# Expert weights split into halves in the attention loop, and all routing entries fetched by one indirect DMA

**Profile.** One profiled execution on the slowest core, in us unless ns is written; L12 is line 12 of the kernel. 1 busy time (PEld: TensorE's weight loads), 2 busy tenths in 40 slices (PEclk: granted clock), 3 DMA queues, 4 the chain that ended last, 5 costly groups with the idle time before them and its releaser, 6 DMA issues. The chain is left out here.

```text
span 2309.4 us, 45170 instructions
## 1 busy us (share of the span) xinstructions
PE 1840.4 (80%) x14318; PEld 1256.2 (54%) x14318; DVE 1267.4 (55%) x3102; ACT 917.5 (40%) x1535; POOL 886.1 (38%) x947
## 2 busy tenths in 40 slices
PE   5547778778787887878756588878399999999997
PEld 2223333333333433333323466767389999999997
DVE  1245555555555555555544377676266666666665
ACT  1214433434434344444423244434144444444443
POOL 1211123231232312332222123666645665566664
PEclk7769987987879888789955798998799999999999
DMA  2330232311322113332020323323022222333222
GB/s 101 71 65 21 47 67 67 60 33 41 66 67 60 39 35 66 67 60 50 22 36 29 104 92 120 100 91 128 19 47 48 46 50 48 48 48 50 48 45 43
DMA packets 119282, 135.38 MB, mean 59 GB/s; under 512 B 20174, under 2 KB 108496, under 8 KB 116784
## 3 DMA queue, kind: packets, MB, share of 16 engines
q1 hardware_dynamic: 89872, 104.64, 17.6%
q0 software_dynamic: 29344, 29.88, 8.2%
HBM read 86.54 MB, written 47.89 MB: 58 GB/s over the span
## 5 line engine op out<-in xcount | busy, mean ns | idle before, releaser
L573 ACT ACTIVATE PR<-SC 98x784 f32<-98x784 f32 x256 | 211.1, 824 | 401.7 <-PE SC L887 398.3
L1092 ACT ACTIVATE H<-hp,B1E 128x256 f32<-128x256 f32 x448 | 212.4, 474 | 341.3 <-PE hp L1320 338.8
L725 DVE TENSOR_REDUCE MX<-SC 98x4 f32<-98x784 f32 x256 | 249.4, 974 | 139.6 <-PE SC L887 139.3
L1180 DVE TENSOR_TENSOR HL<-H,HH 128x256 f16<-128x256 f32 x648 | 302.2, 466 | 22.4
L1320 PE MATMUL hp<-XT,W1H 128*128 128x256 f16 x1792 | 296.5, 273 | 0.0
L1330 PE MATMUL yp<-W2H,HH 128*128 x896 | 244.2, 273 | 0.0
L1330 PE MATMUL yp<-W2L,HH 128*128 x896 | 244.2, 273 | 0.0
L1330 PE MATMUL yp<-W2H,HL 128*128 x896 | 244.2, 273 | 0.0
L1320 PE MATMUL hp<-XT,W1L 128*128 128x256 f16 x896 | 244.2, 273 | 0.0
L1178 DVE CAST HH<-H 128x256 f16<-128x256 f32 x648 | 214.5, 331 | 25.8 <-ACT H L1092 25.8
L1270 POOL DMA_INDIRECT out<-Y,DEST x112 | 186.8, 1668 | 38.1 <-POOL NOUGHT L1232 23.5
(11 more groups left out here) (185 smaller groups left out, 3544.7 us busy)
## 6 DMA issues: line engine op xcount, KB each, us to landing
FL<-in_filt SPq DMA_DIRECT2D x16, 588.0 KB, 7.5
QS<-split_d SPq DMA_DIRECT2D x96, 98.0 KB, 4.9
KS<-split_d SPq DMA_DIRECT2D x96, 98.0 KB, 6.3
W1R<-in_w SPq DMA_DIRECT2D x8, 1024.0 KB
W2R<-in_w SPq DMA_DIRECT2D x8, 1024.0 KB
ROWS<-rows_t SPq DMA_DIRECT2D x25, 256.0 KB, 2.8
T<-t_d SPq DMA_DIRECT2D x25, 256.0 KB
out<-Y SPq DMA_DIRECT2D x25, 256.0 KB, 2.2
```

Source lines behind the costliest of these rows:

```text
L573: nc.scalar.activation(PR[s % 4].rearrange("p h i n -> p h (i n)"), SC[0][0:TT, :, 0:NT], ACT.Exp, scale=HD ** -0.5).then_inc(ex_done, 1)
L725: nc.vector.tensor_reduce(MX[:, 0:2, 2 * pp:2 * pp + 2, combo], SC[1][0:TT, :, 0:NT].rearrange("p h (i n) -> p h i n", i=2), AX.X, ALU.max ...
L1092: nc.scalar.activation(H[f % 4][:], hp[f % 4][:, 0:SLOTS], ACT.Gelu, bias=bias[:, f:f + 1], scale=1.0 / WSCALE).then_inc(gelu_done, 1)
L1180: nc.vector.tensor_tensor(HL[:, f, :], H[f % 4][:], HH[:, f, :], ALU.subtract).then_inc(hl_done, 1)
```

**Timings so far.**

- median of 3 runs: 2295.93 us (2291.19 to 2312.09)
- profiled execution: 2311.18 us, span 2309.4 us
- granted TensorE clock, mean: 0.873
- TensorE / VectorE / ScalarE / GpSimd busy: 80% / 55% / 40% / 38%
- attention loop: to about 1290 us
- first turn of a shared tile: 1290.2 us
- first matmul with routed weights W1H: 1685.4 us
- last matmul with W1H: 2291.4 us

**Reference program.**

```python
x = x5 + gelu(conv(irfft(rfft(x5) * wc)))            # over channels
t = tokens(x)                                        # 32 x 196 x 256
q, k = layernorm(q), layernorm(k)                    # 16 heads of 16
t = t + softmax(q @ k.T / 4) @ v @ w_proj + b_proj   # from _ln_t(t) @ w_qkv
xt = _ln_t(t)
scores = softmax(xt @ gate_w.T); top-2 of 8 experts
for e in range(8):
    out += we[:, None] * (gelu(xt @ w1[e].T + b1[e]) @ w2[e].T + b2[e])
out += gelu(xt @ sw1.T + sb1) @ sw2.T + sb2          # F = 1024
t = t + out
```

**Change tried.** The eight experts' weights are now cut into 64 pieces of 128 x 512. In each of the 16 pairs of the attention loop, four pieces are loaded (SyncE, rounds 0, 4, 8, 12), scaled and rounded (ScalarE, one round later), their remainder formed (VectorE, two rounds later), and both halves stored to DRAM (SyncE, three rounds later). Under the shared tiles the halves are only loaded. The entries of an expert lie in groups of 128 in DRAM, with a new pitch; one indirect DMA fetches 114 groups into 114 partitions, and two transposes on TensorE at tile 3 turn them, with two copies to WALL and TOKEN. The steps that work out places move from tile 2 to tile 0, and become fewer. The core of the diff:

```diff
-CAP = TOK
+CAPG = 50
+CAP = CAPG * P
 NTOP = ROUTED + 1
 T_LOW, T_TILE, T_STEP = 0, NE * NE, NE * NE + NTOP
-T_POS = T_STEP + MAX_TILES
-T_SPARE, T_CAP = T_POS + 2, T_POS + 3
-T_TOKEN = T_CAP + NE
-N_TAB = T_TOKEN + 1
+T_HALF = T_STEP + MAX_TILES
+T_TWO, T_CAP = T_HALF + 1, T_HALF + 2
+N_TAB = T_CAP + NE
+NH = 2 * NTOP
+GROUPS = 464
+FILL_ROWS = GROUPS // 4
+WCH = 512
...
-    entry_d = nc.dram_tensor("entry_d", [NE * CAP + P, 2], F32).ap()
+    entry_d = nc.dram_tensor("entry_d", [GROUPS * P, 2], F32).ap()
+    ws_d = nc.dram_tensor("ws_d", [NE, 2, 2, P, CT * FF], F16).ap()
...
-        FILL = sb("FILL", [P, 2 * NE * CAP // P])
-        FILLT = sb("FILLT", [P, 2])
+        FILL = sb("FILL", [P, C])
+        WC = sb("WC", [P, WCH])
+        WCH_H, WCH_L = sb("WCH_H", [P, WCH], F16), sb("WCH_L", [P, WCH], F16)
...
-                sp.wait_ge(fill_set, 3)
-                sp.dma_start(entry_d[0:NE * CAP].rearrange("(p n) c -> p (n c)", p=P), FILL[:]).then_inc(fill_out, 16)
-                sp.dma_start(entry_d[NE * CAP:], FILLT[:]).then_inc(fill_out, 16)
+                sp.wait_ge(fill_set, 1)
+                for n in range(4):
+                    sp.dma_start(entry_d[n * FILL_ROWS * P:(n + 1) * FILL_ROWS * P].rearrange("(p s) c -> p (s c)", s=P),
+                                 tab[0:FILL_ROWS, N_TAB:]).then_inc(fill_out, 16)
...
-            schedule(sp, front, lambda r, j, u: None, lambda s, j, u: None, centre, lambda i, j, u: None, post,
-                     shared_weights)
-            sp.wait_ge(fill_out, 4 * 16)
+            def rounds(s, j, u):
+
+                k, step = divmod(s, 4)
+                done = count(8 * j + 4 * u + k)
+                if s < STEPS and step == 0:
+                    wait(sp, wc_lo, done)
+                    sp.dma_start(WC[:], (w1, w2)[u][part(j)].rearrange("o p k f -> p (o k f)" )[:, part(k, WCH)]).then_inc(wc_in, 16)
+                if step == 3:
+                    sp.wait_ge(wc_lo, count(8 * j + 4 * u + k + 1))
+                    for h, v in enumerate((WCH_H, WCH_L)):
+                        sp.dma_start(ws_d[part(j), u, h].rearrange("o p n -> p (o n)")[:, part(k, WCH)], v[:]).then_inc(wc_out, 16)
+
+            schedule(sp, front, rounds, lambda s, j, u: None, centre, lambda i, j, u: None, post, shared_weights)
+            sp.wait_ge(wc_out, PAIRS * 8 * 16)
+            sp.wait_ge(fill_out, 6 * 16)
...
                 if s % 4 == 2 and 6 <= s < STEPS:
                     inverse(a, (s - 6) // 4)
+                if s % 4 == 1:
+                    n = 4 * a + s // 4
+                    act.wait_ge(wc_in, 16 * (n + 1))
+                    wait(act, wc_out, 32 * n)
+                    nc.scalar.mul(WCH_H[:], WC[:], WSCALE).then_inc(wc_hi, 1)
...
                 if s % 4 == 3 and s > 4:
                     quarter(a, s // 4 - 1)
+                if s % 4 == 2:
+                    n = 4 * a + s // 4
+                    dve.wait_ge(wc_hi, n + 1)
+                    nc.vector.scalar_tensor_tensor(out=WCH_L[:], in0=WC[:], scalar=WSCALE, in1=WCH_H[:],
+                                                   op0=ALU.mult, op1=ALU.subtract).then_inc(wc_lo, 1)
...
-        ENTRIES = sb("ENTRIES", [P, NTOP, 2, 2])
+        ENTRIES = sb("ENTRIES", [NH, P, 2])
+        WALL = sb("WALL", [P, NTOP, 2])
...
-                free = count(2 * x)
-                wait(sp, w_lo, free)
-                sp.dma_start(WR[0][:], w1[x].rearrange("p k f -> p (k f)")).then_inc(w_in, 16)
-                sp.dma_start(WR[1][:], w2[x].rearrange("p f c -> p (f c)")).then_inc(w_in, 16)
+                for k, w in enumerate((W1H, W1L, W2H, W2L)):
+                    sp.dma_start(w[:, part(x, WN)], ws_d[part(x), k // 2, k % 2].rearrange("o p n -> p (o n)")).then_inc(w_in, 16)
...
-            def weights(x):
-                for k in range(2):
-                    act.wait_ge(w_in, 32 * (x + 1))
-                    nc.scalar.mul(WR[k][:], WR[k][:], WSCALE).then_inc(w_scaled, 1)
...
+                done(ts(PASTH[:], ENDS[:, 0:NE - 1], tab(T_TWO, 1), None, ALU.is_le))
+                done(ts(STEPH[:], NTILES[:, 0:NE - 1], -2.0, float(CAPG), ALU.mult, ALU.add))
+                done(tt(STEPH[:], STEPH[:], PASTH[:], ALU.mult))
+                done(red(ROWH[:], STEPH[:], AX.X, ALU.add))
+                done(ts(IDX[:], ROWH[:], tab(T_HALF, 1), None, ALU.add))
...
-            def weights(x):
-                for k, w in enumerate((W1H, W2H)):
-                    dve.wait_ge(w_scaled, 2 * x + k + 1)
-                    at = part(x, WN)
-                    nc.vector.tensor_scalar(w[:, at], WR[k][:], 1.0, None, ALU.mult).then_inc(w_hi, 1)
...
-                if isinstance(n, int) and n == 2:
+                if isinstance(n, int) and n == 0:
                     places()
+                if isinstance(n, int) and n == TURN_AT:
+                    dve.wait_ge(entries_turned, 1)
+                    nc.vector.tensor_copy(WALL[:].rearrange("p n s -> p (n s)"), hp[0][:, 0:NH]).then_inc(tokens_set, 1)
+                    nc.vector.tensor_copy(TOKEN[:].rearrange("p n s -> p (n s)"), hp[1][:, 0:NH]).then_inc(tokens_set, 1)
...
-                    dve.wait_ge(entries_in, 2 * NTOP * 16)
-                    nc.vector.tensor_copy(TOKEN[:], ENTRIES[:, :, :, 1:2].rearrange("p n s o -> p n (s o)")).then_inc(tokens_set, 1)
...
-            def weights(x):
-                for k, (h, l) in enumerate(((W1H, W1L), (W2H, W2L))):
-                    pool.wait_ge(w_hi, 2 * x + k + 1)
-                    at = part(x, WN)
-                    nc.gpsimd.tensor_tensor(l[:, at], WR[k][:], h[:, at], ALU.subtract).then_inc(w_lo, 1)
-
-            def entries(at):
-
-                gate(at // 19, (placed, 23))
-                for k in range(at, at + 19):
-                    nc.gpsimd.indirect_dma_start(ENTRIES[:, k // 2, k % 2, :], None, entry_d,
-                                                 bass.IndirectOffsetOnAxis(ap=IDX[:, k // 2, k % 2:k % 2 + 1], axis=0)
-                                                 ).then_inc(entries_in, 16)
+            def entries():
+
+                gate(0, (placed, PLACED))
+                nc.gpsimd.indirect_dma_start(ENTRIES[:].rearrange("q s c -> q (s c)"), None,
+                                             entry_d.rearrange("(g s) c -> g (s c)", s=P),
+                                             bass.IndirectOffsetOnAxis(ap=IDX[0:NH, :], axis=0)).then_inc(entries_in, 16)
...
-            for x in range(NE):
-                weights(x)
-                if x > 1:
-                    entries(19 * (x - 2))
-            pool.wait_ge(tokens_set, 1)
+            entries()
+            pool.wait_ge(tokens_set, 2)
...
+                if isinstance(n, int) and n == TURN_AT:
+                    pe.wait_ge(entries_in, 16)
+                    pe.wait_ge(gelu_done, FT * n)
+                    for c in range(2):
+                        mm = nc.tensor.transpose(hp[c][:, 0:NH], ENTRIES[:, :, c:c + 1].rearrange("q s o -> q (s o)"),
+                                                 keep.IDF[0:NH, 0:NH])
+                    mm.then_inc(entries_turned, 1)
+                    pe.wait_ge(tokens_set, 2)
                 network(n, 0 if last(n) else m + u, u, keep.S1H, keep.S1L, keep.S2H, keep.S2L,
                         lambda c, size: slice(c, c + size), 0 if last(n) else None)
                 if last(n):
-                    pe.wait_ge(w_lo, 2 * NE)
+                    pe.wait_ge(w_in, 4 * NE * 16)
```

More of the change, by code:

```diff
@@ L63, in build @@
         keep = Kept(whole, nc)
-        attention(nc, keep, entry_d, rows_t, t2_d, x, filt, cst, conv_wT, conv_b, wqkT, bqk, qk_sb, wv, bv, wp, bp,
+        attention(nc, keep, entry_d, ws_d, rows_t, t2_d, x, filt, cst, conv_wT, conv_b, wqkT, bqk, qk_sb, wv, bv, wp, bp,
                   gate, w1, w2, tab, token_row)
-        experts(nc, keep, entry_d, rows_t, t2_d, w1, b1, w2, b2, out)
+        experts(nc, keep, entry_d, ws_d, rows_t, t2_d, b1, b2, out)
 class Kept:
@@ L76, in __init__ @@
         self.IDH = sb("IDH", [P, P], F16)
+        self.IDF = sb("IDF", [P, P])
         self.S1H, self.S1L = sb("S1H", [P, WN], F16), sb("S1L", [P, WN], F16)
@@ L100, in ring, with attention @@
     return slice(slot * size, (slot + 1) * size) if isinstance(slot, int) else bass.ds(slot * size, size)
-def attention(nc, keep, entry_d, rows_t, t2_d, x, filt, cst, conv_wT, conv_b, wqkT, bqk, qk_sb, wv, bv, wp, bp,
+def attention(nc, keep, entry_d, ws_d, rows_t, t2_d, x, filt, cst, conv_wT, conv_b, wqkT, bqk, qk_sb, wv, bv, wp, bp,
               gate_w, w1, w2, tab, token_row):
@@ L221, in attention @@
         sw_in, sw_scaled, sw_hi, sw_lo = sem("sw_in"), sem("sw_scaled"), sem("sw_hi"), sem("sw_lo")
+        wc_in, wc_hi, wc_lo, wc_out = sem("wc_in"), sem("wc_hi"), sem("wc_lo"), sem("wc_out")
         logits_out, counts_out = sem("logits_out"), sem("counts_out")
@@ L283, in _ @@
                              (QKS[:], qk_sb), (WV[:], wv), (WP[:], wp), (BP[:], bp), (GW[:], gate_w),
```

(59 more changed lines are left out.)

**Effect.** Change in run time: +3.5%.

| | before | after |
|---|---|---|
| median of 4 runs | 2293.56 us | 2380.68 us (2377.34 to 2392.83) |
| ratio of the times | | 1.0351, 95% interval 1.0302 to 1.04 |
| profiled span | 2309.4 us | 2379.9 us |
| granted TensorE clock, mean | 0.873 | 0.852 |
| attention stage (to the first turn of a shared tile) | 1290.2 us | 1466.2 us |

The change is slower by 3.5%. The two halves of it pull apart: the attention stage grew by 176.0 us, the shared stage shrank by 105.3, and the routed stage did not move. The profiled execution of before took 2311.18 us, against a median of 2293.56, so the two traces show 71 of the 87 us between the medians; the other 16 are not in them, and the runs of before alone reach from 2288.59 to 2312.09 us.

What follows compares the result with a forecast made beforehand. The prediction held that TensorE does not limit every shared tile and that ScalarE would stall for pieces in the attention loop: 2296 - 114 + 126 + 28 = 2336, shaded to 2330 us, range 2255 to 2385.

Steps and rivals of the forecast that it cites:

- The stall: Attention loop, first piece behind twelve QS and KS loads: 12.5 us, 9 remaining after absorbed waits; fourteen pairs, 126 us.
- The 64 small operations: Attention loop, scaling and remainder of pieces: 0.5 us ScalarE, 0.6 VectorE each, half costing time, 25 to 30 us.
- the forecast's sum: Whole kernel: 2296 - 114 + 126 + 28 = 2336 us, shaded to 2330 for later TensorE work during the stall.
- The shared stage: 25 shared tiles: 395 us falls towards 25 times 11.05, 276, plus some 5 for transposes and a wait; gain about 114.
- The way to the other side: Attention loop: first piece lands with loads in flight, small operations fill idle time; 5 us per pair, 2252 us; faster 0.23.

**Why the prediction was off in size, point by point.**

**The main cause of the measured outcome.** The changed kernel is slower because ScalarE waits once in each of 14 of the 16 pairs of images, in round 1 of the attention loop, for a piece of weights that SyncE asks for behind twelve loads of queries and keys. This wait is 13.6 us long on average (176.2 us over 13 pairs), and these 13 pairs are 13.2 us longer each, 171 of the 176.0 us by which the attention stage grew. With each piece asked for one round earlier, so that the first one of a pair is asked for in the last round of the pair before, ahead of the twelve loads, and everything else as in the change, the kernel took 2202.77 us, against 2310.63 for the kernel before beside it, and the pair's mean period went from 84.93 back to 72.58 us, against 72.55 before. With nothing but that load and that wait put into the kernel before, it took 2464.16 us, against the same 2310.63.

**The direction and where the loss comes from: right.** Slower was forecast, at 2330 us with a range of 2255 to 2385; the time, 2380.68, lies just inside the range's upper end, and the loss of 87 us is more than twice the 34 forecast. The step that failed is the share of the stall that was to be absorbed: 9 us per pair were to remain, and 13.2 did.

**The stall.** It was put at 12.5 us, with 3.5 absorbed (2.3 us in which the engines waited for a result F, and 1.0 for the keys KS) and 9 left. Its length was nearly right: the exponential of round 2 moved from 4.09 us behind the pair's first one (585.76 less 581.67) to 17.61 (580.92 less 563.31), 13.5 us later. The first part was indeed absorbed, for the exponential of round 3 was late by 11.1 us (19.21 against 8.13). But the next one was late by 13.6 us again (25.95 against 12.31). What had been left out is the clock: TensorE had stood idle for 11.62 us, the granted clock was 0.50 (1.2 GHz) from 580 to 590 us, and two groups of matmuls ahead of that exponential took 2.83 and 2.96 us where they had taken 1.55 and 2.07. So the lower clock took back what the slack had given. The wait of 1.0 us for KS is gone too, but nothing came of it: the exponential behind it follows straight on ScalarE's own work in both traces, and it was late by 13.8 us (32.91 against 19.16). Over the 13 pairs TensorE's busy time grew by 37 us, 2.9 per pair, at a mean granted clock of 0.79 instead of 0.86. The stage grew by 176 us, 12.6 for each of the 14 waits, where 126 were forecast. The Trainium skill describes this in "TensorE: Matmul & The Clock Gate", section "HAM oscillation — how this bites in real kernels": a DMA wait in each pass of a loop lets the clock fall, and each next pass starts with the slow one. In the pair shown the trace agrees with that, with 0.50 granted behind the 11.62 us.

**The 64 small operations: wrong, and in the other direction.** They were to cost 28 us, said to be half of their own time; half of 64 times 1.1 us would have been 35. A piece takes ScalarE 0.62 us and VectorE 0.68, and with the stall away the period is within 0.12 us of that without pieces: both engines spend much of the loop waiting for TensorE's scores, and the work fell into these waits. The 33 MB of added traffic (135 to 169 MB) cost nothing that shows either. This error hid 28 of the 50 us by which the stall was undersized: 50 less 28, plus 9 from the shared stage, are the 31 us by which the 71 us between the two traces exceed the 40 of the forecast's sum.

**The shared stage: right to within 9 us.** 276 us for 25 tiles plus 5 for the turning of entries was forecast, and 289.9 was measured; the gain was 105 us instead of 114. The floor of 11.05 us per tile was taken from one undisturbed pair of tiles. In the kernel after, nearly all tiles take 10.9 to 11.6 us; three are longer. In the tile where the entries are turned, 13.2 us, TensorE waited 1.9 us for the copy to TOKEN. A turn later on waited 2.02 us for its rows, which were in flight beside the weights' halves; its tile took 13.1 us, and the next 12.9 at a granted clock of 0.66 in its first part (1580 to 1585 us). With the entries' half of the change alone the stage shrank by 38.3 us, which leaves 67.0 for the splitting of the weights. Before, the 8 tiles with weights to split took 18.3 to 19.9 us each (from one copy to XT on ScalarE to the next), against 11.05 for an undisturbed one.

**The way to the other side** was that the first piece lands with the loads in flight, that only 5 us per pair are lost, and that the small operations fall into idle time. The last part came true, the first did not. Behind the twelve loads the piece took 7.5 us from its issue, where the median of all pieces was 3.8 (6.2 with that one load put into the kernel before). The Trainium skill states in "DMA: Bandwidth & Descriptors", section "Queues, rings and completion order", that each DMA engine consumes a queue's descriptors in ring order, and these numbers agree with it.

**A remainder.** The forecast's sum was shaded by 6 us for later work done during the stall; in the pair shown TensorE did none of it. Of the 87 us between the medians 16 are not in the two traces and stay unexplained; the kernel before spreads over 23 us by itself.

**What to carry to other kernels.**

Background work put into idle slots of in-order engines was cheap in its operations here and dear in its waits: ask of each new wait when the thing it waits for can be asked for at all, given what stands ahead of it on the issuing engine and in its queue, and fetch it one use earlier. Do not take the slack behind a wait for won: where the granted clock falls, slow matmuls use it up, and 13.2 of 13.6 us stayed here. A change of several parts should be timed part by part: here a gain of 105 us in one stage was outweighed by where a single load stood in SyncE's program.

**What the runs showed of the hardware that was not expected.**

A VectorE step that takes 0.43 us takes 4.16 beside a GpSimd subtraction, and ends with it. Timeline of both engines in the kernel before, in a tile with weights to split:

```profile
1464.55 4.97 POOL L1238 TENSOR_TENSOR W1L<-W1R,W1H 128x2048 f16<-128x2048 f32 x1 [7.84 <-DVE W1H L1156]
1465.52 4.15 DVE L1178 CAST HH<-H 128x256 f16<-128x256 f32 x1
1469.48 4.10 POOL L1238 TENSOR_TENSOR W2L<-W2R,W2H 128x2048 f16<-128x2048 f32 x1
...
1473.78 0.28 DVE L1178 CAST HH<-H 128x256 f16<-128x256 f32 x1
...
1474.01 0.37 PE L1330 MATMUL yp<-S2H,HH 128*128 128x256 f16 x1 [5.88 <-DVE HL L1180]
```

The cast of 0.28 us took 4.15 and ended at 1469.67, when the first subtraction (1469.52) was over. The next VectorE step, the remainder HL, began at 1469.70, took 4.16 us beside the second subtraction and ended when that was over; TensorE, which needed HL, waited 5.88 us. The Trainium skill states the cause in "SBUF — State Buffer", section "Who interferes with whom": a cast in a two-port mode, or a VectorE operation with two inputs from SBUF, and a GpSimd operation that reads SBUF take turns on one pair of ports, and the later one is fully blocked. The trace agrees in both kinds of VectorE operation. In this tile the two blocked steps lost 7.6 us; with the weights' own 2.4 us on VectorE that is 10.0, where the tile lost 8.7 against an undisturbed one (19.7 against 11.05 us). Without subtractions on GpSimd, in the changed kernel, no HL took more than 0.50 us.

The other surprise is how fully the slack took the added work: 64 pieces with 0.62 us on ScalarE, 0.68 on VectorE and three DMAs each left the pair's period at 72.58 us, where it was 72.55 before and 72.46 in the kernel with the entries' half alone.
